# Selective scans of a convolution and Mamba layer pair: dt by one Softplus table, two units at a time, and two small input rings instead of resident column arrays

## The chip, the cores and the metric

The kernel runs on the 8 cores of one Trainium2 chip (two dies of four cores). Four images are computed, two cores to an image: each core gets the image upright or turned by 180 degrees and returns its upper half. The metric is the time of the slowest core in microseconds (us).

## The reference

Two layers, one after the other, on x of shape (4, 192, 128, 128). The first is channel attention with a gated MLP. The second, which holds the part changed here, is a four-direction selective scan:

```
x_dbl = einsum(x_proj_w, xs)              # xs: the image in 4 directions (rows, columns, both reversed)
dts, Bv, Cv = split(x_dbl, [12, 4, 4])
dt = softplus(einsum(dt_proj_w, dts) + dt_proj_b)
A  = -exp(A_log)
h[t] = exp(dt[t] * A) * h[t-1] + dt[t] * Bv[t] * u[t]      # 4 states per channel, 16384 steps
y[t] = sum over states of h[t] * Cv[t]  (+ Ds * u[t])
y = sum of the 4 directions, then layer norm, a gate, a projection, + x
```

## The kernel before

Six functions run one after the other: `attention_statistics`, `attention_and_mlp`, `gate_and_scan_inputs`, `split_and_turn`, `selective_scans`, `output_projection`. The change is in `selective_scans` (and in `layout`, which arranges the weights on the host). It takes the span from about 1968 to 3645 us.

`selective_scans` works in units of 512 steps on 128 lanes: 176 units in all. `scan_units` orders them. Tile 0 holds the last 64 channels twice (forward in the lower 64 lanes, backward in the upper 64); tile 1 holds the first 128 channels. In this text the passes are:

| pass | units | what | y is summed |
|---|---|---|---|
| 1 | 0 to 31 | tile 0, rows, both ways (2 sources) | yes |
| 2 | 32 to 63 | tile 0, columns, both ways (2 sources) | yes |
| 3 | 64 to 79 | tile 1, rows backward, first half | no |
| 4 | 80 to 95 | tile 1, rows backward, second half | yes |
| 5 | 96 to 159 | tile 1, columns forward, then backward | yes |
| 6 | 160 to 175 | tile 1, rows forward | yes |

The work of a unit x, each engine in its own order, written out by hand in a `body` per engine:

- **TensorE (PE)**: `raw_dt` (L2400) projects dt into the one PSUM tile `raw_ps`; `spread_b` (L2418) spreads B over the lanes into `b_ps`, one state per bank, each after the scan of that state in the unit before; `spread_c` (L2418) spreads C; `sum_y` (L2458, in column units of the later passes of a tile also L2454) adds the four states of the unit before into `y_ps`; `sum_final` (L2471) adds tile 0's two directions for the output during pass 3.
- **ScalarE (ACT)**: `e_of` (L2307) takes exp of raw dt, `ln_of` (L2314) takes ln(1 + .) of the clipped exp; `decay` (L2321, four a unit) makes exp(dt * A) into `da`, which has two buffers, so that the decays of unit x+1 wait until unit x-1 is scanned; `copy_c` (L2332, two a unit) moves C out of PSUM; `take_y` (L2337) moves y in column units.
- **VectorE (DVE)**: `clip` (L2060) of the exp, `softplus` (L2217), which takes the larger of raw dt and the ln, and `softplus_tiny` (L2065), which takes the tiny branch; `times_b` (L2224, two a unit, two states each); `scan` (L2238, four a unit); `begin_y` (L2246) or `end_y` (L2256) in the row passes that have them, placed between scans 2 and 3. In single-direction column units (pass 5) `clip` runs on GpSimd instead.
- **GpSimd (POOL)**: `times_u` (L2157), dt times u, two buffers; `times_c` (L2176), h times C.
- **SyncE (SP)** issues all loads. At the start: constants and weights, the first part of u, the row inputs of 3 units (`load_rows`, a ring of 3: four DMAs for a both-ways unit, two for others), the rest of u (8 MB in all), then `load_columns`, which brings `dts_col` (1.5 MB) and `bcs_col` (8 DMAs of 192 KB): the whole column inputs stay resident. After that one refill of the row ring for each row unit, each behind waits on that unit's B and C.

At the change of tiles SP waits for the end of unit 63's inputs, loads new weights and all of u again. ScalarE loads one table set in this function, ahead of the loop.

Of the kernel before, what the change touches and what calls it, by code (L numbers as in the profile page):

```python
# [24 lines left out]
DMA = 16  # L25
# [1830 lines left out]
ROW_DEPTH = 3  # L1856
EXP_CAP = 2.0 ** 63
LOG_MAX = 88.72283
TINY = 2.0 ** -22


RATE_MAX = 2.0 ** 120
DT_MIN = 2.0 ** -113


class Unit:
# [4 lines left out]
    def __init__(self, tile, o, k, passes):  # L1871
# [22 lines left out]
        self.clip_on_pool = self.columns and not self.both  # L1894
# [24 lines left out]
def scan_units():  # L1919
# [6 lines left out]
    gives = begun = added = row = products = 0  # L1926
    slot_loads = [0] * ROW_DEPTH
    for n, x in enumerate(units):
        x.n, x.p = n, n % 2
        x.gives, x.begun, x.added, x.products = gives, begun, added, products  # L1930
        x.row, x.slot = row, row % ROW_DEPTH
# [6 lines left out]
        if not x.columns:  # L1938
            slot_loads[x.slot] += 2 * len(x.sources)
            row += 1  # L1940
        x.slot_loads = slot_loads[x.slot]
# [3 lines left out]
def selective_scans(nc, d):  # L1945

    with ExitStack() as ctx:
# [53 lines left out]
        col_loaded = sem("col_loaded")  # L2001
# [30 lines left out]
        W_DMAS, COL_DMAS, U_CUT = 5, 1 + 2 * SEGMENTS, L // U_CUTS  # L2032
# [6 lines left out]
        def walk(body):  # L2039

            for n, x in enumerate(ALL):
                near = [ALL[m] if 0 <= m < len(ALL) and ALL[m].tile == x.tile else None for m in (n - 1, n + 1, n + 2)]
                body(near[0], x, near[1], near[2])
# [13 lines left out]
        def clip(eng, x):  # L2057

            eng.wait_ge(e_ready, x.n + 1)
            eng.tensor_scalar(ex[:], ex[:], EXP_CAP, DT_MIN, ALU.min, ALU.max).then_inc(clipped, 1)  # L2060

        def softplus_tiny(dve, x):

            dve.wait_ge(dt_max, x.n + 1)
            nc.vector.scalar_tensor_tensor(dt[x.p][:], dt[x.p][:], TINY, ex[:], ALU.max, ALU.min).then_inc(dt_ready, 1)  # L2065

# [3 lines left out]
        def _(sp):  # L2070
# [3 lines left out]
            def load_columns():  # L2074
                sp.dma_start(dts_col[:], d["dts_turned"]).then_inc(col_loaded, DMA)
                for s in range(SEGMENTS):
                    part, s_in_part = divmod(s, SEGMENTS // BC_PARTS)
                    px = slice(s_in_part * STRETCH, (s_in_part + 1) * STRETCH)
                    for e in range(2):
                        at = 2 * ROW_RANK * part + ROW_RANK * e  # L2080
                        sp.dma_start(bcs_col[at:at + ROW_RANK, px], d["bcs"][:, 1, s, e, :, :]).then_inc(col_loaded, DMA)

            def load_rows(x):
                for i, (_, direction, k, _) in enumerate(x.sources):
                    px = slice(k * UNIT, k * UNIT + UNIT)
                    sp.dma_start(dts[x.slot][RANK * i:RANK * (i + 1), :],
                                 d["dts"][direction, 0, :, px]).then_inc(row_loaded[x.slot], DMA)
                    sp.dma_start(bcs[x.slot][ROW_RANK * i:ROW_RANK * (i + 1), :],
                                 d["bcs"][:, 0, k * UNIT // STRETCH, direction // 2, :,
                                          k * UNIT % STRETCH:k * UNIT % STRETCH + UNIT]).then_inc(row_loaded[x.slot], DMA)  # L2090
# [5 lines left out]
            def load_weights(tile):  # L2096
                for dst, name in ((w_row, "w_row"), (w_col, "w_col"), (dt_bias, "dt_bias"), (a_log, "a_log"), (skip, "skip")):
                    sp.dma_start(dst[:], d[name][tile]).then_inc(w_loaded, DMA)

            row_units = [x for x in ALL if not x.columns]  # L2100
            load_weights(0)
            sp.wait_ge(const_ready, 1)
            for n in range(U_CUTS):
# [3 lines left out]
                if n == 0:  # L2107
                    for x in row_units[:ROW_DEPTH]:
                        load_rows(x)
            load_columns()  # L2110
            for x in ALL:
                if x.n == TILE_START:

                    sp.wait_ge(raw_ready, TILE_START)
                    sp.wait_ge(dt_max, TILE_START)
# [23 lines left out]
        def _(pool):  # L2139
            for i in range(ROW_DEPTH):  # L2140
                nc.gpsimd.memset(dts[i][:], 0.0)
                nc.gpsimd.memset(bcs[i][:], 0.0)
# [9 lines left out]
            def times_u(x):  # L2152
# [4 lines left out]
                nc.gpsimd.tensor_tensor(x.shaped(du[x.p][:]), x.shaped(dt[x.p][:]), x.of_u(u),  # L2157
# [31 lines left out]
            def body(before, x, after, later):  # L2189
                if not before:  # L2190
                    halves_ended(ALL[x.n - 1] if x.n else None)
                    times_u(x)
                    if after.clip_on_pool:
                        clip(pool, after)
# [5 lines left out]
                if later and later.clip_on_pool:  # L2200
                    clip(pool, later)
# [7 lines left out]
        def _(dve):  # L2209
# [60 lines left out]
            def body(before, x, after, later):  # L2270
                if not before:
                    start(x.tile)
                    clip(dve, x)
                    softplus(x)
                    softplus_tiny(dve, x)
                    if not after.clip_on_pool:
                        clip(dve, after)
# [13 lines left out]
                if later and not later.clip_on_pool:  # L2291
                    clip(dve, later)
# [6 lines left out]
        def _(act):  # L2299
# [606 lines left out]
```

## Time and profile before

| | us |
|---|---|
| three runs, median (lowest to highest) | 3775.98 (3774.88 to 3781.39) |
| the profiled execution, its own time | 3774.31 |
| its span (slowest core, core 1) | 3772.5 |
| spans of the 8 cores | 3755.8 to 3772.5 |
| mean granted TensorE clock of the cores | 0.851 to 0.855 |

The span is measured from the first to the last instruction; 1.8 us of the execution's own time lie around it. In a row, "busy" is the time in which an engine executes an instruction. Two neighbouring instructions of an engine overlap a little in the records, so that what one adds to a chain (its pitch, start to start of the next) is some 0.08 to 0.1 us below its busy time.

### The profile page before, as it was taken

The numbers are of one execution on the slowest core, as the hardware profiler recorded it, in microseconds if no ns is written. First come the engines' busy times: TensorE is split into PE (matmuls) and PEld (weight loads), VectorE is DVE, ScalarE is ACT, GpSimd is POOL, SyncE is SP. The second block draws the span as 40 slices with busy tenths as digits, with TensorE's granted clock in tenths as the row PEclk, the third lists the DMA queues.
The fourth block names the chain that finished last, engine by engine and source line by source line (L and its number), as shares of the span: only waits on it lengthen the run. The fifth ranks groups of instructions, "written<-read, shape, count | busy, mean of one in ns | idle before, by whom it ended". The sixth has DMA issues, their size and how long they took to land. (4 is left out here: it accounts for less than half of the span.)

```text
span 3772.5 us, 33840 instructions; the slowest of 8 cores (3755.8 to 3772.5 us)
## 1 busy us (share of the span) xinstructions
PE 2808.9 (74%) x8328; PEld 1264.0 (34%) x8328; DVE 3309.5 (88%) x4097; ACT 2299.8 (61%) x3378; POOL 2009.6 (53%) x1427
## 2 busy tenths in 40 slices
PE   6888888368888868877504888777677767776768
PEld 2444444234444433322101222333122334443322
DVE  6999999789989819999714999999899999999968
ACT  5888887335665548877512666666555666666633
POOL 4666665334445447777312666777135555555643
PEclk9999999579999989988656888888678898888879
DMA  3211211133343325543274000000300000000037
GB/s 87 61 57 59 62 56 47 41 78 100 101 105 97 92 73 142 166 120 95 71 104 119 10 10 9 1 1 5 107 17 5 2 1 1 1 1 1 30 86 205
DMA packets 167442, 228.54 MB, mean 61 GB/s; under 512 B 35885, under 2 KB 79597, under 8 KB 164754
## 3 DMA queue, kind: packets, MB, share of 16 engines
q1 hardware_dynamic: 167250, 226.39, 22.9%
q8 instruction: 71, 1.16, 0.1%
q14 instruction: 121, 0.99, 0.1%
HBM read 122.56 MB, written 103.78 MB: 60 GB/s over the span
## 5 line engine op out<-in xcount | busy, mean ns | idle before, releaser
L2238 DVE TENSOR_TENSOR_SCAN d_h<-d_da,d_h,d_b_ps 128x512 f32<-128x512 f32 x680 | 835.4, 1262 | 0.6
L2176 POOL TENSOR_TENSOR d_hc<-d_h,d_hc 128x512 f32<-128x512 f32 (+2 forms) x384 | 632.6, 1647 | 315.2 <-DVE d_h L2238 302.3
L2458 PE MATMUL d_y_ps<-d_hc,d_ident 128*128 128x256 f32 (+1 forms) x1280 | 549.6, 560 | 5.5 <-POOL d_hc L2176 4.4
L2321 ACT ACTIVATE d_da<-d_dt,d_zero,d_a 128x512 f32<-128x512 f32 x704 | 532.6, 805 | 1.9 <-DVE d_dt L2065 1.4
L2157 POOL TENSOR_TENSOR d_du<-d_dt,d_u 128x512 f32<-128x512 f32 x176 | 247.8, 1408 | 418.3 <-DVE d_dt L2065 317.1
L348 DVE SCALAR_TENSOR_TENSOR a_acc_ps<-a_raw,a_wdw,a_acc_ps 96x512 f32<-96x512 f32 x693 | 461.1, 737 | 0.0
L2224 DVE TENSOR_TENSOR d_b_ps<-d_b_ps,d_du 128x1024 f32<-128x1024 f32 x352 | 429.4, 1220 | 0.0
L641 PE MATMUL a_qkv_ps<-a_x,a_wqkv 96*96 96x512 f32 x768 | 395.0, 657 | 0.0
L306 POOL TENSOR_TENSOR a_qc<-a_qc,a_prod 96x512 f32<-96x512 f32 x231 | 293.2, 1269 | 123.2 <-ACT a_prod L526 102.2
L2458 PEld LDWEIGHTS d_y_ps<-d_hc,d_ident 128*128 128x128 f32 x1280 | 276.2, 227 | 169.3 <-issue 127.5
L2418 PE MATMUL d_b_ps<-d_bcs_col,d_sel 96*64 96x512 bf16 (+1 forms) x512 | 156.2, 423 | 217.1 <-DVE d_h L2238 214.4
L2332 ACT COPY d_hc<-d_c_ps 128x512 f32<-128x512 f32 (+2 forms) x320 | 238.5, 745 | 121.1 <-PE d_c_ps L2418 119.9
L1032 DVE SCALAR_TENSOR_TENSOR b_acc_ps<-b_raw,b_wdw,b_acc_ps 96x512 f32<-96x512 f32 x448 | 302.5, 742 | 0.0
L2307 ACT ACTIVATE d_ex<-d_raw_ps,d_dt_bias 128x512 f32<-128x512 f32 x176 | 120.9, 687 | 290.8 <-PE d_raw_ps L2400 228.3
L2314 ACT ACTIVATE d_dt<-d_ex,d_zero 128x512 f32<-128x512 f32 x176 | 127.7, 725 | 231.8 <-DVE d_ex L2060 231.8
L1508 DVE SCALAR_TENSOR_TENSOR c_acc_ps<-c_raw,c_cw,c_acc_ps 96x512 f32<-96x512 f32 x396 | 266.1, 746 | 0.0
L952 POOL TENSOR_TENSOR b_hid_low<-b_hid,b_hid_high 128x512 fp32r<-128x512 f32 x96 | 122.5, 1276 | 250.5 <-ACT b_hid L1071 250.3
L2418 PE MATMUL d_b_ps<-d_bcs,d_sel 96*64 96x512 bf16 (+1 forms) x448 | 119.3, 420 | 166.8 <-DVE d_h L2238 166.1
L526 ACT ACTIVATE a_prod<-a_raw,a_consts,a_wdw 96x512 f32<-96x512 f32 x297 | 233.2, 809 | 5.5 <-ACT a_k_squares L537 5.2
L2400 PE MATMUL d_raw_ps<-d_dts,d_w_row 96*64 96x512 f32 (+1 forms) x224 | 105.8, 745 | 164.9 <-DMA d_bcs<-bcs 155.3
L641 PEld LDWEIGHTS a_qkv_ps<-a_x,a_wqkv 96*96 96x96 f32 x768 | 131.7, 182 | 187.1 <-issue 187.0
L1680 PE MATMUL c_xz_ps<-c_xg,c_w_in 96*96 96x512 f32 x384 | 192.6, 648 | 0.2 <-issue 0.2
(237 smaller groups left out, 5729.2 us busy)
## 6 DMA issues: line engine op xcount, KB each, us to landing
b_raw<-v SPq DMA_DIRECT2D x64, 288.0 KB, 5.7
a_x_in<-in_x SPq DMA_DIRECT2D x32, 384.0 KB, 3.6
x<-a_x SPq DMA_DIRECT2D x32, 384.0 KB, 3.0
v<-a_v_raw SPq DMA_DIRECT2D x32, 384.0 KB, 4.1
b_x<-x SPq DMA_DIRECT2D x32, 384.0 KB, 4.9
x<-b_x SPq DMA_DIRECT2D x32, 384.0 KB, 3.4
y<-b_y SPq DMA_DIRECT2D x32, 384.0 KB, 3.1
c_y<-y SPq DMA_DIRECT2D x32, 384.0 KB
```

The lines of the kernel that those rows point to most:

```text
L306: nc.gpsimd.tensor_tensor(qc[k.p][:, 1], first, prod[(k.c * PTAPS + t) % PRODS][:], ALU.add).then_inc(add_seq, 1)
L348: ins = nc.vector.scalar_tensor_tensor(out if t == 8 else acc_ps[n][:], window, w, acc_ps[n][:], ALU.mult, ALU.add)
L641: last = nc.tensor.matmul(qkv_ps[t % 2][:], wqkv[:, h, t * P:(t + 1) * P], x1[k.p][:, h], start=(h == 0), stop=(h == 1))
L1032: ins = nc.vector.scalar_tensor_tensor(v[k.p][:, h] if t == 8 else acc_ps[h][:], window, w, acc_ps[h][:], ALU.mult, ALU.add)
L1508: ins = nc.vector.scalar_tensor_tensor(acc_ps[h][:], window, w, acc_ps[h][:], ALU.mult, ALU.add)
L2157: nc.gpsimd.tensor_tensor(x.shaped(du[x.p][:]), x.shaped(dt[x.p][:]), x.of_u(u), ALU.mult).then_inc(du_ready, 1)
L2176: nc.gpsimd.tensor_tensor(c, states, c, ALU.mult).then_inc(hc_ready, 1)
L2224: nc.vector.tensor_tensor(b_ps[:, n], b_ps[:, n], du[x.p][:].unsqueeze(1).broadcast_to([LANES, 2, UNIT]), ALU.mult).then_inc(dbu_ready, 1)
L2238: nc.vector.tensor_tensor_scan(x.run(h[x.p][:, n]), x.run(da[x.p][:, n]), x.run(b_ps[:, n]), initial, ALU.mult, ALU.add).then_inc(scanned, 1)
L2321: nc.scalar.activation(da[x.p][:, n], dt[x.p][:], ACT.Exp, scale=a[:, o:o + 1], bias=zero[:, 0:1]).then_inc(da_ready, 1)
L2418: return nc.tensor.matmul(out[lanes], pick.broadcast_to([K, lanes.stop - lanes.start]), moving, start=True, stop=True)
L2458: last = nc.tensor.matmul(out, ident[:], hc_of(x)[:, state], start=(state == 0 and not (x.o and x.columns)), stop=(state == STATES - 1))
```

## The change

Softplus is computed by one ScalarE instruction from the raw dt in PSUM, with `Softplus` of another table set, for two units at a time: in every even unit x, behind its second `copy_c`, ScalarE loads the softplus table, computes units x+2 and x+3, and loads the exp table again. The exp, the clip, the ln, and the two VectorE steps fall away. `dt` has four buffers instead of two. TensorE's `raw_dt` of x+2 keeps its place; that of x+3 goes behind `spread_b` of x+1 and waits until ScalarE has read the one before out of `raw_ps`. At the start of a tile the first two units are done the same way, one behind the other, ahead of the first decay.

The resident column arrays go. Every unit, of rows or columns, loads its dt inputs into a ring of 6 and its B and C inputs into a ring of 4; each ring is refilled behind its own waits. The first 6 and 4 are issued behind the first part of u. The contraction of the projections shrinks from 96 rows to 24 (dt) and 48 (B and C). GpSimd clears 10 small tiles ahead of everything instead of 6.

```
-ROW_DEPTH = 3
+DTS_DEPTH, BCS_DEPTH = 6, 4
...
-        dts_col = sb("dts_col", [K, L // DT_PARTS])
-        bcs_col = sb("bcs_col", [K, L // BC_PARTS], BF16)
...
-        dts = [sb(f"dts{i}", [K, UNIT]) for i in range(ROW_DEPTH)]
-        bcs = [sb(f"bcs{i}", [K, UNIT], BF16) for i in range(ROW_DEPTH)]
+        dts = [sb(f"dts{i}", [2 * RANK, UNIT]) for i in range(DTS_DEPTH)]
+        bcs = [sb(f"bcs{i}", [2 * ROW_RANK, UNIT], BF16) for i in range(BCS_DEPTH)]
...
-        ex = sb("ex", [LANES, UNIT])
-        dt = [sb(f"dt{p}", [LANES, UNIT]) for p in range(2)]
+        dt = [sb(f"dt{i}", [LANES, UNIT]) for i in range(DT_DEPTH)]
...
@@ SyncE
                 if n == 0:
-                    for x in row_units[:ROW_DEPTH]:
-                        load_rows(x)
-            load_columns()
+                    for x in ALL[:DTS_DEPTH]:
+                        load_dts(x)
+                    for x in ALL[:BCS_DEPTH]:
+                        load_bcs(x)
...
-                if not x.columns and x.row + ROW_DEPTH < len(row_units):
-
+                if x.n + DTS_DEPTH < len(ALL):
+                    sp.wait_ge(raw_ready, x.n + 1)
+                    load_dts(ALL[x.n + DTS_DEPTH])
+                if x.n + BCS_DEPTH < len(ALL):
                     sp.wait_ge(b_ready, (x.n + 1) * STATES)
-                    sp.wait_ge(raw_ready, x.n + 1)
                     sp.wait_ge(c_ready, x.gives_after * 2)
-                    load_rows(row_units[x.row + ROW_DEPTH])
+                    load_bcs(ALL[x.n + BCS_DEPTH])
...
@@ VectorE
                 times_b(x, 0)
-                if after:
-                    softplus(after)
                 scan(x, 0)
-                if after:
-                    softplus_tiny(dve, after)
                 times_b(x, 1)
...
                 scan(x, 3)
-                if later and not later.clip_on_pool:
-                    clip(dve, later)
...
@@ ScalarE
+            def softplus(*units):
+                nc.scalar.preload_act_table_set("softplus")
+                for x in units:
+                    act.wait_ge(raw_ready, x.n + 1)
+                    if x.n >= DT_DEPTH:
+                        act.wait_ge(du_ready, x.n - DT_DEPTH + 1)
+                        act.wait_ge(da_ready, (x.n - DT_DEPTH + 1) * STATES)
+                    nc.scalar.activation(dt[x.n % DT_DEPTH][:], raw_ps[:], ACT.Softplus,
+                                         bias=dt_bias[:, x.o:x.o + 1]).then_inc(dt_ready, 1)
+                nc.scalar.preload_act_table_set("natural_log_exp_and_others")
...
-                if after:
-                    ln_of(after)
...
                 copy_c(x, 0)
                 decay(x, 2)
                 decay(x, 3)
-                if later:
-                    e_of(later)
                 if after:
                     decay(after, 0)
                     decay(after, 1)
                 copy_c(x, 1)
+                if latest and x.n % 2 == 0:
+                    softplus(later, latest)
                 if before:
                     take_y(before)
...
@@ TensorE
             def raw_dt(x):
-                wait_inputs(x)
-                pe.wait_ge(dt_max, x.n)
+                pe.wait_ge(dts_loaded[x.dts_slot], x.dts_loads * DMA)
+                pe.wait_ge(dt_ready, x.n)
...
-                if later:
+                if latest and x.n % 2 == 0:
                     raw_dt(later)
                 spread_c(x, 1)
                 if before:
...
                 if after:
                     spread_b(after, 0)
                     spread_b(after, 1)
+                if latest and x.n % 2 == 0:
+                    raw_dt(latest)
                 if 0 <= x.n - TILE_START < OUT_UNITS:
                     sum_final(x.n - TILE_START)
```

## Rows read from the trace of the kernel before

**Rows 1.** The page: busy time, share of span, instructions of each engine.
```profile
PE 2808.9 (74%) x8328; PEld 1264.0 (34%) x8328; DVE 3309.5 (88%) x4097; ACT 2299.8 (61%) x3378; POOL 2009.6 (53%) x1427
```

**Rows 2.** Windows, one per pass: start:end, length, busy per engine, clock, DMA.
```profile
1991.55:2359.70 368.15, 262.53 (x760) 85.19 (x760) 307.63 (x321) 199.53 (x258) 196.26 (x98) 0.81 0.14 34
2359.70:2652.86 293.16, 221.34 (x962) 106.54 (x961) 284.31 (x294) 174.39 (x288) 212.91 (x161) 0.84 0.05 14
2652.86:2793.73 140.87, 97.72 (x157) 23.83 (x158) 136.76 (x146) 77.07 (x113) 20.31 (x16) 0.69 0.19 55
2793.73:2954.72 160.99, 123.73 (x283) 48.54 (x281) 150.79 (x159) 98.52 (x130) 96.24 (x49) 0.83 0.02 6
2954.72:3481.15 526.43, 372.96 (x1279) 212.88 (x1279) 526.43 (x517) 348.38 (x574) 297.50 (x255) 0.88 0.00 1
3481.15:3640.00 158.85, 122.12 (x286) 50.07 (x286) 149.87 (x156) 94.46 (x124) 94.76 (x47) 0.84 0.08 28
```

**Rows 3.** Groups by line, two steps of softplus: count, busy us, mean ns, idle before.
```profile
L2307 ACT ACTIVATE d_ex<-d_raw_ps,d_dt_bias 128x512 f32<-128x512 f32 x176 | 120.9, 687 | 290.8 <-PE d_raw_ps L2400 228.3 <-DVE d_dt L2065 52.1 <-issue 9.6
...
L2060 DVE TENSOR_SCALAR d_ex<-d_ex 128x512 f32<-128x512 f32 x112 | 54.1, 483 | 18.7 <-ACT d_ex L2307 18.7
```

**Rows 4.** Timeline of VectorE in pass 5: start, busy, what.
```profile
3308.12 1.21 DVE L2224 TENSOR_TENSOR d_b_ps<-d_b_ps,d_du 128x1024 f32<-128x1024 f32 x1
3309.23 0.74 DVE L2217 SCALAR_TENSOR_TENSOR d_dt<-d_raw_ps,d_dt_bias,d_dt 128x512 f32<-128x512 f32 x1
3309.89 1.27 DVE L2238 TENSOR_TENSOR_SCAN d_h<-d_da,d_h,d_b_ps 128x512 f32<-128x512 f32 x1
3311.08 0.67 DVE L2065 SCALAR_TENSOR_TENSOR d_dt<-d_dt,d_ex 128x512 f32<-128x512 f32 x1
3311.66 1.23 DVE L2224 TENSOR_TENSOR d_b_ps<-d_b_ps,d_du 128x1024 f32<-128x1024 f32 x1
3312.80 3.61 DVE L2238 TENSOR_TENSOR_SCAN d_h<-d_da,d_h,d_b_ps 128x512 f32<-128x512 f32 x3
```

**Rows 5.** Timeline of ScalarE in pass 5.
```profile
3305.95 1.51 ACT L2321 ACTIVATE d_da<-d_dt,d_zero,d_a 128x512 f32<-128x512 f32 x2
3307.36 0.57 ACT L2332 COPY d_hc<-d_c_ps 128x512 f32<-128x512 f32 x1
3307.82 0.38 ACT L2337 COPY d_y<-d_y_ps 128x256 f32<-128x256 f32 x1
...
3308.90 0.59 ACT L2332 COPY d_hc<-d_c_ps 128x512 f32<-128x512 f32 x1
```

**Rows 6.** Timeline of ScalarE in an earlier stage that changes tables.
```profile
1700.32 1.24 ACT L1595 ACTIVATE c_raw<-c_xz_ps,c_bias_in 96x512 f32<-96x512 f32 x2
1701.66 1.28 ACT L1570 ACT_TABLE_LOAD   x1
1702.95 0.68 ACT L1573 ACTIVATE c_log_var<-c_stat_ps,c_consts 96x512 f32<-96x512 f32 x1
```

**Rows 7.** Timeline of the start of the scans; idle time before in brackets.
```profile
1968.37 0.52 POOL L2142 MEMSET d_bcs<- 96x512 bf16 x1
...
2028.01 0.90 SPq L2088 DMA_DIRECT2D d_bcs<-bcs  x1
...
2047.69 1.98 PE L2400 MATMUL d_raw_ps<-d_dts,d_w_row 96*64 96x512 f32 x4 [42.53 <-DMA d_bcs<-bcs]
...
2053.46 1.08 DVE L2246 SCALAR_TENSOR_TENSOR d_y<-d_u,d_skip_sum,d_y_ps 64x512 f32<-64x512 f32 x1 [45.75 <-PE d_y_ps L2458]
```

**Rows 8.** Timeline in the middle of pass 1.
```profile
2129.49 1.80 PE L2400 MATMUL d_raw_ps<-d_dts,d_w_row 96*64 96x512 f32 x4
...
2133.67 1.10 DVE L2246 SCALAR_TENSOR_TENSOR d_y<-d_u,d_skip_sum,d_y_ps 64x512 f32<-64x512 f32 x1 [0.53 <-PE d_y_ps L2458]
...
2138.68 1.08 PE L2400 MATMUL d_raw_ps<-d_dts,d_w_row 96*64 96x512 f32 x4
```

**Rows 9.** Timeline of TensorE in pass 3: the final sums of one unit.
```profile
2706.38 3.68 PE L2471 MATMUL d_c_ps<-d_y,d_ident 128*64 128x512 f32 x4
```

More of the change, by code:

```diff
@@ L1937, in scan_units @@
         x.gives_after, x.products_after = gives, products
[L1938 to L1941, printed above, removed]
+        dts_loads[x.dts_slot] += len(x.sources)
+        bcs_loads[x.bcs_slot] += len(x.sources)
+        x.dts_loads, x.bcs_loads = dts_loads[x.dts_slot], bcs_loads[x.bcs_slot]
     return units
@@ L2041, in walk @@
             for n, x in enumerate(ALL):
-                near = [ALL[m] if 0 <= m < len(ALL) and ALL[m].tile == x.tile else None for m in (n - 1, n + 1, n + 2)]
-                body(near[0], x, near[1], near[2])
+                near = [ALL[m] if 0 <= m < len(ALL) and ALL[m].tile == x.tile else None for m in (n - 1, n + 1, n + 2, n + 3)]
+                body(near[0], x, near[1], near[2], near[3])
         def c_of(x, q):
@@ L2072, in _, with load_dts, load_bcs @@
             sp.dma_start(sel32[:], d["sel"]).then_inc(sel_loaded, DMA)
[L2074 to L2083, printed above, removed]
-                for i, (_, direction, k, _) in enumerate(x.sources):
[L2085 to L2090, printed above, removed]
+            def load_dts(x):
+                for i, (_, direction, k, _) in enumerate(x.sources):
+                    s, at = divmod(k * UNIT, STRETCH)
+                    if x.columns:
+                        rows = d["dts_turned"][2 * RANK * s + RANK * (direction // 2):, at:at + UNIT][0:RANK]
+                    else:
+                        rows = d["dts"][direction, 0, :, k * UNIT:k * UNIT + UNIT]
+                    sp.dma_start(dts[x.dts_slot][RANK * i:RANK * (i + 1), :], rows).then_inc(dts_loaded[x.dts_slot], DMA)
+            def load_bcs(x):
+                for i, (_, direction, k, _) in enumerate(x.sources):
+                    s, at = divmod(k * UNIT, STRETCH)
+                    sp.dma_start(bcs[x.bcs_slot][ROW_RANK * i:ROW_RANK * (i + 1), :],
+                                 d["bcs"][:, int(x.columns), s, direction // 2, :,
+                                          at:at + UNIT]).then_inc(bcs_loaded[x.bcs_slot], DMA)
             def store(n, rows, k):
@@ L2139, in _ @@
         def _(pool):
-            for i in range(ROW_DEPTH):
+            for i in range(DTS_DEPTH):
                 nc.gpsimd.memset(dts[i][:], 0.0)
+            for i in range(BCS_DEPTH):
                 nc.gpsimd.memset(bcs[i][:], 0.0)
@@ L2187, in halves_ended, with body @@
                     pool.wait_ge(hc_ready, x.products_after)
-            def body(before, x, after, later):
+            def body(before, x, after, later, latest):
                 if not before:
@@ L2268, in start, with body @@
                 dve.wait_ge(skip_ready, t + 1)
-            def body(before, x, after, later):
+            def body(before, x, after, later, latest):
                 if not before:
                     start(x.tile)
[L2273 to L2277, printed above, removed]
                 times_b(x, 0)
-                if after:
-                    softplus(after)
                 scan(x, 0)
-                if after:
-                    softplus_tiny(dve, after)
                 times_b(x, 1)
@@ L2320, in decay @@
                 o = x.o * STATES + n
-                nc.scalar.activation(da[x.p][:, n], dt[x.p][:], ACT.Exp, scale=a[:, o:o + 1],
+                nc.scalar.activation(da[x.p][:, n], dt[x.n % DT_DEPTH][:], ACT.Exp, scale=a[:, o:o + 1],
                                      bias=zero[:, 0:1]).then_inc(da_ready, 1)
@@ L2416, in spread @@
                     out = out.rearrange("p (w h) -> p w h", h=OUT_H)
-                return nc.tensor.matmul(out[lanes], pick.broadcast_to([K, lanes.stop - lanes.start]), moving,
+                return nc.tensor.matmul(out[lanes], pick.broadcast_to([2 * ROW_RANK, lanes.stop - lanes.start]), moving,
                                         start=True, stop=True)
             def spread_b(x, n):
-                wait_inputs(x)
+                pe.wait_ge(bcs_loaded[x.bcs_slot], x.bcs_loads * DMA)
                 if x.n:
@@ L2472, in sum_final, with body @@
                 last.then_inc(final_summed, 1)
-            def body(before, x, after, later):
+            def body(before, x, after, later, latest):
                 if not before:
@@ L2837, in layout @@
     out["skip"] = skip
-    sel = np.zeros((rows_used, 2, 2, 2 * STATES), np.float32)
-    for part in range(2):
-        for e in range(2):
-            for k in range(3):
-                for r in range(2 * STATES):
-                    sel[48 * part + 24 * e + 8 * k + r, part, e, r] = 1
+    sel = np.zeros((2, 3, 2 * STATES, 2, 2 * STATES), np.float32)
+    for i in range(2):
+        for r in range(2 * STATES):
+            sel[i, :, r, i, r] = 1
+    sel = sel.reshape(2 * 3 * 2 * STATES, 2, 2 * STATES)
     out["sel"] = sel
```

114 lines of the change are left out of this document (27 added, 87 removed).

## The prediction

> **What bounds the kernel now.** I read the page first: VectorE is the busiest engine of the whole run, at 88% of the span [rows 1]. An average hides the stage, so I then cut the scans into their six passes and divided each window by its units [rows 2]. The reader is to see two kinds of pass.
>
> In pass 5 VectorE is busy for all 526.43 us: 8.23 us a unit, against 5.83 on TensorE, 5.44 on ScalarE and 4.65 on GpSimd. Pass 2 (8.88 of VectorE a unit; TensorE 6.92, GpSimd 6.65, ScalarE 5.45) and pass 3 (8.55; TensorE 6.11, ScalarE 4.82) are of the same kind. What leaves VectorE there shortens the unit, until the next engine is reached.
>
> In passes 1, 4 and 6, which sum y of whole rows, a unit takes longer than VectorE's work. Pass 1 is 368.15 us, of which 45.75 are one stall [rows 7]; the rest is 10.08 a unit, with VectorE at 9.61 and TensorE at 8.20. Passes 4 and 6 take 10.06 and 9.93, with VectorE at 9.42 and 9.37, TensorE at 7.73 and 7.63. There VectorE waits before `begin_y`, 0.53 us in the unit shown, for TensorE's sums [rows 8]. The chain is scan 3, `times_c`, the sums, `begin_y`, scan 3 of the next unit.
>
> The stall: after 2 units VectorE stands for 45.75 us, as TensorE waits 42.53 us for a B/C load of the fourth unit, issued at 2028.01, read at 2047.69 [rows 7]. In the code its refill stands behind all of u (8 MB) and the column arrays (3 MB).
>
> **The change, part by part.**
>
> *VectorE.* `softplus` and `softplus_tiny` go: by start-to-start times 3309.89 - 3309.23 = 0.66 and 3311.66 - 3311.08 = 0.58 us [rows 4], 1.24 in each of 176 units, 218 us. The clip goes in 112 units: 54.1 us busy, some 44 after overlap [rows 3]. What stays of a unit: 1.11 + 1.19 + 1.14 + 3.53 = 6.97, take 7.0 [rows 4], and with `begin_y` or `end_y` (1.10 busy, some 1.0 in the chain [rows 8]) 8.0. These are the floors.
>
> *ScalarE.* Exp and ln fall away and one Softplus comes. No row has a Softplus; the nearest is the exp that read the same PSUM tile with the same bias, 0.687 us [rows 3], and the decays at 0.76 each [rows 5] bound it from above among 128x512 activations. I take 0.69. New are two table loads for each two units: from the end of the activation before (1700.32 + 1.24 = 1701.56) to the start of the one behind (1702.95) is 1.39 us [rows 6]. Between the two Softplus lies a round trip: the second raw dt may be projected only when the first is read, 1.08 to 1.80 us on TensorE in a two-source unit [rows 8], and some 0.1 for each handover. The burst is 2 x 1.39 + 2 x 0.69 + 1.3 to 1.9 = 5.4 to 6.1 us.
>
> Is it hidden? In pass 5 ScalarE's rest of a unit is four decays (1.41 for two), two copies of 0.46 and a y copy of some 0.28 [rows 5]: 4.02. Two units and a burst take 8.04 + 5.4 to 6.1 = 13.4 to 14.1, against VectorE's 14.0. So ScalarE just keeps up. Nor does order harm much: the burst of an even unit x comes behind the first two decays of x+1, so what it makes late is the third. From the first C copy of x it is 0.46 + 2.82 + 0.46 + burst + 0.28 + 0.46 + 0.70 = 10.6 to 11.3 us to that decay's end. That copy starts 0.78 us behind the unit (3308.90 against 3308.12 [rows 4, 5]), so 11.4 to 12.1. VectorE wants it at 7.0 + 1.11 + 1.19 + 1.14 + 1.18 = 11.6. The wait is 0 to 0.5 per pair. I take 7.1 a unit for pass 5. Without that cover (the decays late by the whole burst) each pair would lose some 5.6 us.
>
> For pass 2 GpSimd adds itself: 6.65 busy a unit [rows 2], plus its handovers, close to the floor; and two sources lengthen the round trip. I take 7.3. In pass 3 ScalarE has no copies, but TensorE's final sums (3.68 us a unit [rows 9]) stand between the spreads of B; the new `raw_dt` of x+3 stands ahead of them in every second unit. From scan 1 of x to the second `times_b` of x+1 VectorE now leaves 3 x 1.18 less one, 1.14 and 1.19, some 4.7 us, and TensorE needs 0.5 + 3.68 + 0.8 = 5.0, with the raw dt some 6.1. Waits of 0.3 and 1.4 in turn: 7.9 a unit.
>
> In passes 1, 4 and 6 the floor of 8.0 is met by TensorE's own 8.20, 7.73 and 7.63. Ahead of the second sum one raw dt falls out of every second unit and the other stays; the burst delays the C copy of odd units, on which the next C spread waits. Bounds are 8.2 (8.0, 8.0) and no gain. I take the middle: 9.1, 9.0 and 8.95. TensorE's time of the same matmuls with 24 and 48 rows of contraction is in no row; I take it unchanged, and the middle leaves half a us on either side.
>
> Of TensorE's clock: pass 1 has a granted 0.81, pass 3 0.69 and pass 5 0.88 of 2.4 GHz [rows 2], a mix of its two levels, and the same four-matmul raw dt took 1.80 and 1.08 [rows 8]. Where the stretch is packed tighter, I assume the same mix.
>
> *The loads.* The 3 MB ahead of the first refills go, and the ring holds 4 units of B/C instead of 3, 6 of dt. The DMA share of the profile stays at or under 0.19 in every pass [rows 2], so transfers are no bound. SP now issues four DMAs for each two-source unit in column passes too, two for others. An issue was 0.90 at its dearest behind a full queue [rows 7], so 3.6 in a unit of 7 or more, and it runs up to four units ahead: nothing. The stall should nearly go: u alone lies ahead, and four units at 9 us pass before the fifth's B/C is wanted, some 36 us. I leave 3 us of it. Four more memsets of 0.52, some 0.47 each, stand ahead of everything: +1.9 [rows 7]. So 45.75 - 3 - 1.9 = 41. What bounds it: from 0 (the queue is as slow as before) to 46.
>
> *Sum.* Pass 1: 32 x (10.08 - 9.1) = 31, and 41 for the stall. Pass 2: 32 x (8.88 - 7.3) = 51. Pass 3: 16 x (8.80 - 7.9) = 14. Pass 4: 16 x (10.06 - 9.0) = 17. Pass 5: 64 x (8.23 - 7.1) = 72. Pass 6: 16 x (9.93 - 8.95) = 16. Together 242. The profiled execution's own time is 3774.3, 1.7 under the median of the runs, so 3774.3 - 242 = 3532, and some 3534 beside that median. All floors at once would give 60 + 60 + 29 + 33 + 79 + 31 + 44 = 336: 3438.
>
> **Rivals.**
>
> *The stall stays* (the fifth unit's load waits behind u as long as the fourth's did). For it: the refill still follows u in SP's order. Against: a quarter less lies ahead of it, and one more unit is in the ring. 3532 + 41 = 3573.
>
> *ScalarE becomes the bound.* Its pair in pass 5 has next to no room (13.4 to 14.1 in 14.0), so anything more in the burst shows in full. If the second raw dt came behind a group of TensorE's other work, as the 3.68 us of [rows 9] in place of the 1.08 assumed, a pair would take 2.6 more: pass 5 comes to 8.15 (gain 5), pass 2 to 8.25 (20), pass 3 to 8.1 (11), passes 1, 4 and 6 to 9.6, 9.5 and 9.5 (15, 9, 7): 67, with the stall's 41 108, so 3666. Against it: the next activation started 1.29 us after a load began [rows 6]. The Trainium skill, page "ScalarE: Activation LUTs", section "What ACT_TABLE_LOAD costs", puts a switch of sets at about 2.66 us, the 1.283 us load and a drain of some 1.38, and its rules for kernel authors say to do all of one set before switching; that speaks against a kernel which now switches 88 times each way. The load agrees with the trace, the drain doesn't show in [rows 6]; by that page each pair would take some 2.5 us more and the sum come to about this rival's 3666 instead of 3532.
>
> *Slower: the burst lies wholly on the path.* Were the first decays of x+1 late by it too, a pair would be VectorE's floor and 5.6: 9.8 a unit in passes 2, 3 and 5 (+29, +16, +100), 10.8 in passes 1, 4 and 6 (+23, +12, +14), 194 less 41: 3927. It decides from 336 / 88 = 3.8 us of the 5.6 exposed in each pair. Against it: two decays and both C copies of the unit stand ahead of the burst, and dt is two units ahead.
>
> **How the numbers follow.** The forecast with its bounds 0.68, the stall 0.10, ScalarE bound 0.14, slower 0.06, and 0.02 that losses between cancel the gain. The likeliest's own range is 3450 (near all floors) to 3600 (no gain in passes 1, 4 and 6, 64 us more). To leave out no more than 2 in 10 the range goes on to ScalarE's case: 3450 to 3670. A measurement of this kernel tells some 0.2%, 8 us, from no change: faster 0.91, same 0.02, slower 0.07.
>
> **What would show it.** VectorE's start-to-start period per unit: near 7.1 in pass 5, 7.3 in pass 2, about 9 in passes 1, 4 and 6. The idle time of 45.75 before the third unit's `begin_y` should be gone, with none of tens of us at the fifth unit. The table loads: 176 of 1.28 in the loop, with the next activation 1.3 to 1.4 behind. The chain in pass 5 should show VectorE with few waits; if scans wait for decays by 2 us a pair, the ScalarE case holds, by 5 the slower one. A Softplus well above 0.8 us, or a TensorE at lower clock throughout, would make the forecast wrong.

## The result, and the profile after

The changed kernel takes 3831.77 us (runs from 3815.72 to 3856.14) against 3775.43 us before: ratio 1.0155, 95% interval 1.0086 to 1.0224. Measured once more (the last experiment below) it took 3826.19 against 3776.12: 1.0104, 1.0048 to 1.016. It is slower by 1.0 to 1.6%, where 3534 had been forecast. Some executions of every kernel are slowed by a lower clock on the cores of a die, in stages that no edit touches too: the clearly slowed ones are left out of the medians and ratios here (with them the medians are 3842.22 for the changed kernel, 3836.69 for rings_small and 3594.64 for pad96_take_y, and the expectations below go by the first two), and since the first profiled execution of the changed kernel lost 30 us that way ahead of the scans, the windows below are from core 2 of its second.

The page's line of engines, against [rows 1]:

```profile
PE 3169.2 (82%) x8328; PEld 1322.0 (34%) x8328; DVE 3075.4 (80%) x3633; ACT 2427.7 (63%) x3378; POOL 1959.1 (51%) x1367
```

VectorE has lost 464 instructions and 234 us, as intended. TensorE executes the same 8328 matmuls and is busy 360 us longer; it is now the busiest engine. In the windows below, summed over the passes, it is busy for 1439 us against the 1200 of [rows 2], 239 us longer.

Next the windows of the six passes, against [rows 2]. Columns: start:end, length, busy of TensorE, weight loads, VectorE, ScalarE and GpSimd, granted clock (a share of 2.4 GHz), share of the DMA engines, GB/s.

```profile
1987.90:2344.83 356.93, 320.02 (x764) 89.60 (x762) 259.62 (x224) 222.38 (x260) 191.16 (x97) 0.70 0.13 30
2344.83:2623.63 278.80, 235.36 (x960) 112.09 (x960) 231.92 (x198) 196.17 (x285) 212.55 (x161) 0.71 0.07 22
2623.63:2774.57 150.94, 110.90 (x159) 23.23 (x159) 114.08 (x97) 88.97 (x115) 21.54 (x17) 0.61 0.18 55
2774.57:2955.80 181.23, 161.75 (x284) 45.41 (x282) 128.38 (x112) 109.24 (x129) 91.63 (x46) 0.68 0.02 5
2955.80:3501.67 545.87, 463.51 (x1278) 219.73 (x1279) 461.86 (x386) 398.31 (x575) 259.39 (x194) 0.70 0.02 6
3501.67:3670.95 169.28, 147.86 (x288) 44.15 (x286) 128.38 (x111) 103.35 (x123) 92.61 (x47) 0.76 0.08 27
```

The reader is to see three things. VectorE's busy time fell in every pass, in pass 5 from 526.43 to 461.86. The granted clock fell in every pass, in pass 1 from 0.81 to 0.70 and in pass 5 from 0.88 to 0.70. And passes 3 to 6 are longer than before; pass 1 is 11 us shorter only because the 45.75 us stall is gone, and pass 2 is 14 shorter where 51 had been forecast.

What VectorE waits for, in the scans of the first profile (total us, times, longest):

```profile
DVE d_b_ps L2187 <- PE d_b_ps L2349: 158.9, 75, 4.5
DVE d_y L2209 <- PE d_y_ps L2389: 146.3, 48, 5.1
DVE d_out_y L2219 <- PE d_y_ps L2389: 36.6, 13, 4.8
...
DVE d_h L2201 <- ACT d_da L2271: 4.8, 2, 2.5
```

All large waits are for TensorE; the decays, of which the prediction was most afraid, are late twice. A pair of units in pass 5 shows how. TensorE first, then ScalarE, then VectorE (start, busy, what, idle time before):

```profile
3304.49 0.90 PE L2349 MATMUL d_b_ps<-d_bcs,d_sel 48*128 48x512 bf16 x2
3306.69 2.04 PE L2335 MATMUL d_raw_ps<-d_dts,d_w_dt 24*128 24x512 f32 x2 [1.30 <-ACT d_dt L2262]
3308.66 1.03 PE L2349 MATMUL d_b_ps<-d_bcs,d_sel 48*128 48x512 bf16 x2
3309.49 0.63 PE L2349 MATMUL d_c_ps<-d_bcs,d_sel 48*128 48x256 bf16 x2
3311.28 1.19 PE L2385 MATMUL d_y_ps<-d_y,d_ident 128*128 128x256 f32 x2 [1.16 <-ACT d_y L2287]
3312.27 1.91 PE L2389 MATMUL d_y_ps<-d_hc,d_ident 128*128 128x256 f32 x4
...
3318.16 1.03 PE L2389 MATMUL d_y_ps<-d_hc,d_ident 128*128 128x256 f32 x4
3319.12 1.12 PE L2335 MATMUL d_raw_ps<-d_dts,d_w_dt 24*128 24x512 f32 x2
```

```profile
3304.56 1.28 ACT L2256 ACT_TABLE_LOAD   x1
3305.86 0.69 ACT L2262 ACTIVATE d_dt<-d_raw_ps,d_dt_bias 128x512 f32<-128x512 f32 x1
3308.77 0.69 ACT L2262 ACTIVATE d_dt<-d_raw_ps,d_dt_bias 128x512 f32<-128x512 f32 x1 [2.22 <-PE d_raw_ps L2335]
3309.47 1.28 ACT L2264 ACT_TABLE_LOAD   x1
3310.77 0.37 ACT L2287 COPY d_y<-d_y_ps 128x256 f32<-128x256 f32 x1
```

```profile
3300.02 1.23 DVE L2187 TENSOR_TENSOR d_b_ps<-d_b_ps,d_du 128x1024 f32<-128x1024 f32 x1 [2.21 <-PE d_b_ps L2349]
...
3307.13 1.20 DVE L2187 TENSOR_TENSOR d_b_ps<-d_b_ps,d_du 128x1024 f32<-128x1024 f32 x1
...
3317.09 1.23 DVE L2187 TENSOR_TENSOR d_b_ps<-d_b_ps,d_du 128x1024 f32<-128x1024 f32 x1 [2.21 <-PE d_b_ps L2349]
```

VectorE's two units take 3307.13 - 3300.02 = 7.11 and 3317.09 - 3307.13 = 9.96 us: one at the floor that was forecast, the next 2.85 above it. TensorE stands 1.30 us for the first Softplus and 1.16 us for the copy of y (`take_y`), which ScalarE now does behind the burst of table loads and Softplus; and between and behind these the same four-matmul sum takes 1.91 us, where a little later it takes 1.03. These are two suspects: **the clock** (theory A) and **the y copy's place** (theory B).

Theory A: TensorE's matmuls with 24 and 48 rows of contraction instead of 96 are granted less of the clock, which makes all its matmuls longer, those of unchanged shape too. Theory B: TensorE idles behind ScalarE's burst and is late for that reason alone. A rival to both: the price is in the switches of tables.

### The profile page after: what moved, and what is told of

Read it like the earlier page. It is cut to its first block and busy times, and to the rows that moved or that the text cites. A ratio compares the mean times of both kernels' runs of the same rounds, so it can differ in the third digit from the quotient of the medians.

```text
span 3854.4 us, 33951 instructions; the slowest of 8 cores (3808.3 to 3854.4 us)
## 1 busy us (share of the span) xinstructions
PE 3169.2 (82%) x8328; PEld 1322.0 (34%) x8328; DVE 3075.4 (80%) x3633; ACT 2427.7 (63%) x3378; POOL 1959.1 (51%) x1367
## 5 line engine op out<-in xcount | busy, mean ns | idle before, releaser
L2149 POOL TENSOR_TENSOR d_hc<-d_h,d_hc 128x512 f32<-128x512 f32 (+2 forms) x384 | 623.9, 1625 | 699.5 <-DVE d_h L2201 616.9
L2389 PE MATMUL d_y_ps<-d_hc,d_ident 128*128 128x256 f32 (+1 forms) x1280 | 687.7, 679 | 5.4 <-POOL d_hc L2149 3.1
L2187 DVE TENSOR_TENSOR d_b_ps<-d_b_ps,d_du 128x1024 f32<-128x1024 f32 x352 | 427.1, 1213 | 175.7 <-PE d_b_ps L2349 158.9
L2271 ACT ACTIVATE d_da<-d_dt,d_zero,d_a 128x512 f32<-128x512 f32 x704 | 515.7, 806 | 0.4
L2335 PE MATMUL d_raw_ps<-d_dts,d_w_dt 24*64 24x512 f32 (+1 forms) x480 | 274.6, 854 | 191.3 <-DMA d_dts<-dts 108.5
L2389 PEld LDWEIGHTS d_y_ps<-d_hc,d_ident 128*128 128x128 f32 x1280 | 319.1, 267 | 250.8 <-issue 206.9
L2349 PE MATMUL d_b_ps<-d_bcs,d_sel 48*64 48x512 bf16 (+1 forms) x960 | 269.1, 471 | 84.2 <-DVE d_h L2201 79.4
L2262 ACT ACTIVATE d_dt<-d_raw_ps,d_dt_bias 128x512 f32<-128x512 f32 x176 | 120.9, 687 | 188.1 <-PE d_raw_ps L2335 187.0
L1680 PE MATMUL c_xz_ps<-c_xg,c_w_in 96*96 96x512 f32 x384 | 222.4, 734 | 0.0
L2349 PE MATMUL d_c_ps<-d_bcs,d_sel 48*64 48x256 bf16 (+3 forms) x768 | 201.3, 398 | 1.1 <-ACT d_hc L2282 0.8
L2349 PEld LDWEIGHTS d_b_ps<-d_bcs,d_sel 48*64 48x64 bf16 (+1 forms) x960 | 59.6, 110 | 392.4 <-issue 377.7
```

What stands on the lines that cost most here:

```text
L2149: nc.gpsimd.tensor_tensor(c, states, c, ALU.mult).then_inc(hc_ready, 1)
L2187: nc.vector.tensor_tensor(b_ps[:, n], b_ps[:, n], du[x.p][:].unsqueeze(1).broadcast_to([LANES, 2, UNIT]), ALU.mult).then_inc(dbu_ready, 1)
L2271: nc.scalar.activation(da[x.p][:, n], dt[x.n % DT_DEPTH][:], ACT.Exp, scale=a[:, o:o + 1], bias=zero[:, 0:1]).then_inc(da_ready, 1)
L2335: last = nc.tensor.matmul(raw_ps[lanes], w_dt[:, direction, lanes], moving[:, ::-1] if backwards else moving, start=True, stop=True)
L2349: return nc.tensor.matmul(out[lanes], pick.broadcast_to([2 * ROW_RANK, lanes.stop - lanes.start]), moving, start=True, stop=True)
L2389: last = nc.tensor.matmul(out, ident[:], hc_of(x)[:, state], start=(state == 0 and not (x.o and x.columns)), stop=(state == STATES - 1))
```

## The experiments

**Rows back to 96 (pad96).** The tiles, the weights and the selectors get zero rows up to 96; nothing else differs from the changed kernel.

```
...
-        dts = [sb(f"dts{i}", [2 * RANK, UNIT]) for i in range(DTS_DEPTH)]
-        bcs = [sb(f"bcs{i}", [2 * ROW_RANK, UNIT], BF16) for i in range(BCS_DEPTH)]
+        dts = [sb(f"dts{i}", [K, UNIT]) for i in range(DTS_DEPTH)]      # K = 96
+        bcs = [sb(f"bcs{i}", [K, UNIT], BF16) for i in range(BCS_DEPTH)]
...
```

> The changed kernel with its dt and B/C tiles, dt weights and selectors filled with zero rows to 96, so that each projection contracts over 96 rows as before, and nothing else changed. Theory A (rows): the granted clock fell because the matmuls use 24 and 48 rows of the array instead of 96, and the slow clock is what costs. Then the clock of pass 5 goes from 0.70 back to about 0.85, the pair of units there from 17.07 us to 15 or less, and the time to 3700 or less. Theory B (order): the burst of table loads holds up the y copy of ScalarE and through it the queue of TensorE, whose idle time then lowers the clock. Then nothing moves by more than 0.5% from 3842 and the clock of pass 5 stays at 0.70.

Measured 3645.28 us, ratio 0.9649 (0.9611 to 0.9688): 181 to 187 us from zero rows. Its passes 1 and 5:

```profile
1987.64:2270.12 282.48, 226.79 (x764) 75.86 (x760) 260.12 (x224) 221.49 (x260) 191.41 (x97) 0.96 0.17 38
...
2829.91:3373.17 543.26, 430.16 (x1278) 245.27 (x1279) 460.80 (x386) 398.06 (x575) 259.17 (x194) 0.71 0.02 6
```

Pass 1 goes from 0.70 to 0.96 and loses 74 us. Pass 5 keeps its clock (0.71, where theory A had it near 0.85) and its length: the time came out as theory A has it, but there something else holds the clock.

**The y copy ahead of the burst (take_y_first).** Rows stay at 24 and 48.

```
+                if before:
+                    take_y(before)
                 if latest and x.n % 2 == 0:
                     softplus(later, latest)
-                if before:
-                    take_y(before)
```

> The changed kernel with ScalarE's y copy of the unit before put ahead of the burst of table loads and Softplus, and nothing else changed. Theory B: TensorE's idle 1.16 us ahead of the first y matmul (L2385) goes, the matmuls behind it start some 2 us earlier, and passes 2 and 5 (96 units) gain 1 to 2.2 us a pair: 50 to 100 us, 3740 to 3790. Theory A: the slow clock stays, and the time stays within 25 us of 3842.

Measured 3795.79 us, 1.0057 (1.0028 to 1.0085): 30 to 36 us under the changed kernel's two medians, between the two forecasts. The 1.16 us wait of TensorE is gone, but pass 5 gains next to nothing: 8.59 us a unit at clock 0.65 on core 3, which begins the scans at 1988.10, and 8.37 at 0.70 on the slowest core. The order alone does not explain the loss.

**The rings without the Softplus, with 96 and with 24 and 48 rows (rings_96, rings_small).** Both are the kernel before, with its exp, clip and ln, and with the two rings in place of the column arrays; they differ in the rows alone.

```
-        dts_col = sb("dts_col", [K, L // DT_PARTS])
-        bcs_col = sb("bcs_col", [K, L // BC_PARTS], BF16)
...
+        dts = [sb(f"dts{i}", [K, UNIT]) for i in range(DTS_DEPTH)]           # rings_96: K = 96
+        dts = [sb(f"dts{i}", [2 * RANK, UNIT]) for i in range(DTS_DEPTH)]    # rings_small
...
```

> The kernel before with only the loads changed: rings of 6 and 4 for every unit in place of the resident column arrays, contraction over 96 rows kept by zero rows; softplus by exp, clip, ln and VectorE as before. Both theories: the stall of 45.75 us goes, the rest of the units keeps its periods (8.2 in pass 5, 8.85 in pass 2): 3725 to 3740.

> As the one before, but the contractions over 24 and 48 rows as in the changed kernel. Theory A: the granted clock of the passes falls from 0.81 to 0.88 to about 0.7 without any Softplus on ScalarE, TensorE's sums get longer in passes 1, 4 and 6, and the time is 30 us or more above that of the kernel with 96 rows. Theory B: the same as with 96 rows within 10 us, and the same clock.

Measured 3728.14 us (0.9867, 0.9821 to 0.9914) and 3832.23 us (1.015, 1.01 to 1.0199). Nothing of the Softplus is in either, and the rows alone cost 104 us. Pass 5 of the one and of the other:

```profile
2908.65:3435.09 526.44, 371.73 (x1279) 213.92 (x1279) 526.44 (x516) 348.50 (x574) 297.00 (x255) 0.87 0.02 7
```

```profile
2964.06:3534.80 570.74, 518.08 (x1279) 237.74 (x1279) 529.85 (x516) 350.73 (x574) 296.95 (x255) 0.65 0.02 6
```

TensorE's 1279 instructions go from 371.73 to 518.08 us busy. VectorE's are nearly unchanged (526.44 and 529.85), but VectorE no longer fills the pass. One group of each over the whole run, by line and shape (count, busy, mean ns, idle before), a sum of y whose shape is 128 rows in both:

```profile
L2436 PE MATMUL d_y_ps<-d_hc,d_ident 128*128 128x512 f32 x512 | 311.6, 740 | 2.8 <-POOL d_hc L2169 1.6 <-issue 1.1
```

```profile
L2436 PE MATMUL d_y_ps<-d_hc,d_ident 128*128 128x512 f32 x512 | 369.2, 861 | 2.8 <-POOL d_hc L2169 1.6 <-issue 1.1
```

740 ns with the neighbours at 96 rows, 861 with them at 24 and 48: the neighbours' rows slow a matmul that is not changed. A simpler rival would be that a matmul with fewer rows takes longer by itself. The raw dt matmuls, which have 24 rows in rings_small and 96 in rings_96, speak against it (shortest, median and longest, in ns):

```profile
L2382 PE MATMUL d_raw_ps<-d_dts,d_w_dt x480: 587/826/1217, 1986.4 to 3682.7; 24*64 24x512 f32 x86, 24*128 24x512 f32 x74
L2382 PE MATMUL d_raw_ps<-d_dts,d_w_dt x480: 590/643/1193, 1986.3 to 3569.0; 96*64 96x512 f32 x86, 96*128 96x512 f32 x74
```

The shortest and the longest are nearly alike; only more of them are long. This is theory A, shown without the Softplus. The rings themselves are worth 3772.93 - 3728.14 = 45 us, which is the stall.

**Both repairs, and which tile counts (pad96_take_y, pad_dt96_take_y, pad_bc96_take_y, pad128_take_y).** All have the y copy first; 96 rows for both inputs, for dt alone, for B and C alone, and 128 for both.

```
...
-        w_dt = sb("w_dt", [2 * RANK, DIRS, LANES])
...
-        dts = [sb(f"dts{i}", [2 * RANK, UNIT]) for i in range(DTS_DEPTH)]
+        w_dt = sb("w_dt", [96, DIRS, LANES])       # dt alone
...
+        dts = [sb(f"dts{i}", [96, UNIT]) for i in range(DTS_DEPTH)]
...
```

> The changed kernel with both repairs: contractions over 96 rows by zero rows, and ScalarE's y copy ahead of the burst. If the two faults are separate (rows lower the clock in passes 1, 4 and 6; the late y copy stops TensorE in passes 2 and 5): the pairs of pass 5 go from 17.07 us to about 15.3, the size seen in undisturbed pairs of the kernel with the y copy ahead, 32 x 1.8 = 57 us there and some 12 in pass 2, so 3575 (3555 to 3600). If the rows' repair already holds all there is: 3625 or more.

> The same, but only the dt projection over 96 rows; B and C over 48. If the dt matmuls (480 of fp32) carry the effect, the time is within 20 us of the one with both at 96, and the clock of pass 1 is 0.85 or more. If the B and C spreads (1728 of bf16) carry it, the clock of pass 1 stays near 0.67 and the time near 3796.

> The same, but only the B and C spreads over 96 rows; dt over 24. The mirror of the one before: near the kernel with both at 96 if B and C carry the effect, near 3796 with a clock of 0.67 in pass 1 if dt does; in between if each counts by its share.

> The same with all contractions over 128 rows. If the clock rises with the rows in use, the passes still below full clock at 96 rows (pass 3 at 0.69, pass 2 at 0.81) gain and the time is 10 us or more under that with 96 rows. If 96 rows are enough: the same within 8 us.

| rows of dt, of B and C | median us | ratio to before (95%) |
|---|---|---|
| 24, 48 (take_y_first) | 3795.79 | 1.0057 (1.0028 to 1.0085) |
| 96, 48 | 3661.13 | 0.9679 (0.9638 to 0.9719) |
| 24, 96 | 3613.14 | 0.9552 (0.9508 to 0.9595) |
| 96, 96 | 3552.22 | 0.9389 (0.933 to 0.9448) |
| 128, 128 | 3528.64 | 0.936 (0.9285 to 0.9436) |

Either input alone brings more than half of it (135 and 183 us), both together 244, so neither carries it alone and their gains overlap. With the order mended pass 5 profits too: 464.06 us at 0.86 with 96 rows, where pad96 had 543.26 at 0.71. At 96 rows the earlier y copy is worth 3645 - 3552 = 93 us in all, 79 of them in pass 5. From 96 to 128 rows come another 24. The six passes with 128 rows:

```profile
1992.19:2275.39 283.20, 228.62 (x764) 75.86 (x760) 260.31 (x223) 221.29 (x260) 191.60 (x97) 0.96 0.16 38
2275.39:2518.80 243.41, 190.08 (x962) 98.87 (x962) 229.12 (x198) 194.21 (x286) 213.09 (x161) 0.94 0.09 27
2518.80:2662.57 143.77, 94.51 (x158) 21.58 (x158) 113.83 (x97) 88.63 (x115) 21.52 (x17) 0.79 0.17 57
2662.57:2799.23 136.66, 101.94 (x284) 40.78 (x282) 128.66 (x113) 107.86 (x129) 91.82 (x46) 0.98 0.03 7
2799.23:3262.62 463.39, 334.19 (x1278) 197.63 (x1278) 454.32 (x387) 391.53 (x575) 258.49 (x192) 0.93 0.03 8
3262.62:3399.62 137.00, 102.39 (x287) 42.65 (x287) 128.59 (x112) 102.57 (x124) 94.88 (x48) 0.98 0.10 33
```

VectorE is the bound again in pass 5: 454.32 of 463.39 us. Its waits for the spreads of B and for the sums of y, over the scans:

```profile
DVE d_b_ps L2187 <- PE d_b_ps L2349: 41.4, 24, 3.9
DVE d_y L2209 <- PE d_y_ps L2389: 20.7, 36, 2.0
```

158.9 and 146.3 us had stood there in the changed kernel. This version beats both kernels.

**128 rows with the y copy left behind the burst (pad128).** The changed kernel with zero rows, and nothing else.

> The changed kernel with contractions over 128 rows by zero rows, the y copy left behind the burst as in the change. If the order fault is separate from the rows: pass 5 keeps pairs of some 17 us and a clock near 0.75, and the time is 50 to 75 us above the 3529 of the kernel with both repairs (3580 to 3605). If a full array makes the order harmless: within 15 us of 3529.

Measured 3536.04 us, 0.9359 (0.9335 to 0.9383), against 3528.64 with the copy first (0.936, 0.9285 to 0.9436): no difference that can be told, since the kernel before, run beside each, moved by 6 us between the measurements too (3772.93 to 3779.30). Had the fault of order been a cost of its own, 3580 to 3605 was expected. TensorE's waits for the y copy over the scans (total us, times, longest), in pad96 and in pad128:

```profile
PE d_y_ps L2385 <- ACT d_y L2287: 66.5, 46, 1.9
PE d_y_ps L2385 <- ACT d_y L2287: 80.5, 46, 1.9
```

The waits are no shorter with 128 rows. Yet with pass 5 at 0.93, as it is here, a unit takes 7.33 us in spite of them; with 96 rows it was 0.71 and 8.49. So the wait is hardly a cost of its own: it costs where the clock is low behind it.

**The rings with 128 rows and the old softplus (rings_128).**

> The kernel before with rings for every unit, softplus by exp, clip, ln and VectorE as before, contractions over 128 rows. The third point of the row series without Softplus (24 and 48 rows: 3837, 96 rows: 3728). If the clock follows the rows: clock of pass 1 from 0.85 to 0.95, its units from 10.08 us to VectorE's 9.6, some 15 us each in pass 1 and 8 in passes 4 and 6, so about 3695 to 3710. If 96 rows were enough: 3728 within 8. Its distance to 3529 is then what Softplus on ScalarE with the earlier y copy is worth: some 170.

Measured 3710.39 us, 0.9841 (0.9791 to 0.9891), at the upper edge of what was expected: pass 1 reached a clock of 0.91 and 9.93 us a unit, not 0.95 and 9.6. Without the Softplus the series of rows is 3832, 3728, 3710: past 96 rows there is little to get while VectorE is the bound. The Softplus is worth 3710 - 3536 = 174 us at 128 rows.

**Without the loads of tables (no_table_loads).** pad128_take_y without the 176 loads in the loop; in place of Softplus stands a scaled Relu, so that dt has other values.

```
-                nc.scalar.preload_act_table_set("softplus")
...
-                    nc.scalar.activation(dt[x.n % DT_DEPTH][:], raw_ps[:], ACT.Softplus,
+                    nc.scalar.activation(dt[x.n % DT_DEPTH][:], raw_ps[:], ACT.Relu, scale=1.0 / 64,
...
-                nc.scalar.preload_act_table_set("natural_log_exp_and_others")
```

> The kernel with 128 rows and the earlier y copy, with the 176 table loads of the loop left out and Softplus replaced by a scaled Relu of the exp table's set, so that dt has other values. If the loads are hidden under VectorE, as forecast for pass 5 (0 to 0.5 us a pair exposed): 3529 within 25 us. If they are on the path in part: 1 us or more of each of 88 pairs, 3440 or less.

Measured 3499.28 us, 0.9263 (0.9238 to 0.9288): 29 us under pad128_take_y, just outside the 25 expected if the loads are hidden and far from the 3440 if they are not, for loads that take 176 x 1.28 = 226 us on ScalarE. Half of the 29 is pass 3 (143.77 to 128.92), a quarter pass 5 (463.39 to 455.89). The rival with the switches is worth a small part of what was lost.

**The changed kernel once more (after_again).**

> The changed kernel as it is, once more. The profiled execution of it had a granted clock of 0.74 to 0.78 over its cores and lost 30 us ahead of the scans, in code that the change does not touch; two of its other executions had 0.78 to 0.80. If the low clock ahead of the scans belongs to the change, it is there again, the scans begin near 2021 us and the median stays near 3842. If it was that execution alone, the scans begin near 1992, the clock of the cores is 0.78 to 0.80, the median is 3810 to 3835 and the ratio to before 1.010 to 1.016. In both cases the passes of the scans should keep their periods (11.4 us a unit in pass 1, 9.2 in pass 2, 8.5 in pass 5, each within 0.4) if it is the contraction of 24 and 48 rows that lowers the clock there; were those periods owed to the disturbed execution, they would come down towards the 8.8 and 7.7 of passes 1 and 2 with 96 rows.

Measured 3826.19 us, 1.0104 (1.0048 to 1.016). On core 2 the stages ahead of the scans are as before (the scans begin at 1987.90; the mean clock of its die is 0.79, as expected, that of the other 0.77) and the passes take 11.15, 8.71, 9.43, 11.33, 8.53 and 10.58 us a unit. Pass 2 alone moved by more than the 0.4 allowed: 9.24 in the first execution, so a third of its distance to the 7.7 with 96 rows was not the change's. The other periods stayed, and with them the low clock in the scans; it is the change's, the one ahead of the scans is not.

## Why the prediction was wrong

In us for each pass; the forecast is the length in [rows 2] less the gain of the sum:

| pass | before | forecast | changed kernel | 128 rows, y copy first |
|---|---|---|---|---|
| 1 | 368 | 296 | 357 | 283 |
| 2 | 293 | 242 | 279 | 243 |
| 3 | 141 | 127 | 151 | 144 |
| 4 | 161 | 144 | 181 | 137 |
| 5 | 526 | 454 | 546 | 463 |
| 6 | 159 | 143 | 169 | 137 |
| sum | 1648 | 1406 | 1683 | 1407 |

**The step that failed** is "TensorE's time of the same matmuls with 24 and 48 rows of contraction is in no row; I take it unchanged", with "Where the stretch is packed tighter, I assume the same mix". It was a term with no row, put at nothing with half a us a unit in passes 1, 4 and 6 as its only margin, though [rows 8] showed that the same matmuls could take 1.08 or 1.80 us. The runs show 104 us for it alone (rings_small against rings_96) and 181 to 187 with the Softplus beside it (the changed kernel against pad96), 290 to 296 with 128 rows (against pad128). The warning was in the text ("a TensorE at lower clock throughout would make the forecast wrong"), but no chance and no price went with it; the slower rival was another mechanism, and its mark, decays late, is not in the trace.

The Trainium skill, page "TensorE: Matmul & The Clock Gate", section "What's actually happening", says that the gate follows how busy TensorE has been. This case's trace does not bear that out if busy is read as the profile's busy time: rings_small is busy for 518.08 of 570.74 us in pass 5 at 0.65, rings_96 for 371.73 of 526.44 at 0.87. The same page, section "LDWEIGHTS (loading the stationary operand)", says that the rows of contraction do not change the time of a weight load. The trace agrees (the weight loads of raw dt take 127 to 333 ns with 24 rows in rings_small, 132 to 338 with 96 in rings_96), but that rule doesn't reach what happened here, where the rows changed the granted clock of everything around them.

**Left out**: the y copy behind the burst is in the sum as 0.28 us of ScalarE's time, but not that TensorE's next sum waits for it. That wait is in the trace, 1.16 us in the pair shown. Putting the copy first is worth 30 to 36 us at 24 and 48 rows, 93 at 96, and 7 at 128, which cannot be told from nothing.

**VectorE: right.** The units of 7.1 us are there, every second one in the changed kernel, most of them with 128 rows. **ScalarE: right.** By line in the changed kernel:

```profile
L2262 ACT ACTIVATE d_dt<-d_raw_ps,d_dt_bias 128x512 f32<-128x512 f32 x176 | 120.9, 687 | 188.1 <-PE d_raw_ps L2335 187.0
L2256 ACT ACT_TABLE_LOAD x88 | 112.9, 1283 | 2.0 <-DVE d_a L2229 0.5
```

Softplus takes 687 ns, as assumed from [rows 3]. In the burst the activation behind a load starts 1.30 us after it (3304.56, 3305.86), as in [rows 6]. The drain of some 1.38 us that the Trainium skill, page "ScalarE: Activation LUTs", section "What ACT_TABLE_LOAD costs", puts beside the load is not in the trace, and without the loads the time fell by 29 us for 88 pairs, 0.33 a pair, where the prediction's estimate from that page was some 2.5. The wait of 0 to 0.5 us per pair was sized rightly.

**The stall: right.** Forecast 41 us, measured 45 (rings_96). The first `begin_y`, which stands in the second unit and not, as the prediction has it, in the third, waits 3.35 us in the changed kernel, where [rows 7] has 45.75.

```profile
2042.66 1.08 DVE L2209 SCALAR_TENSOR_TENSOR d_y<-d_u,d_skip_sum,d_y_ps 64x512 f32<-64x512 f32 x1 [3.35 <-PE d_y_ps L2389]
```

**Pass 3: mis-sized.** 7.9 us a unit forecast, 8.99 with 128 rows at clock 0.79. One pair there, TensorE and VectorE of pad128_take_y:

```profile
2598.45 2.04 PE L2335 MATMUL d_raw_ps<-d_dts,d_w_dt 128*128 128x512 f32 x2 [1.65 <-ACT d_dt L2262]
2600.43 3.68 PE L2402 MATMUL d_c_ps<-d_y,d_ident 128*64 128x512 f32 x4
2604.04 1.13 PE L2349 MATMUL d_b_ps<-d_bcs,d_sel 128*128 128x512 bf16 x3
```

```profile
2604.99 1.23 DVE L2187 TENSOR_TENSOR d_b_ps<-d_b_ps,d_du 128x1024 f32<-128x1024 f32 x1 [3.93 <-PE d_b_ps L2349]
```

The second raw dt first waits 1.65 us for the Softplus to read the one before; then come its own 2.04 and the sums' 3.68, and the spread is 3.93 us late where 1.4 was forecast. I had put the raw dt ahead of the sums and forgotten that it waits there itself.

That the sum with 128 rows (1407) meets the forecast (1406) is in part luck: passes 3 and 5 were 17 and 9 us too low, passes 1, 4 and 6 together 26 too high.

**Still open**: what in the rows the chip counts. Only 24, 48, 96 and 128 were tried, nothing between. Zeros were as good as data (pass 5 at 0.87 in rings_96, whose added input rows are zero, and at 0.88 in the kernel before, whose arrays hold the inputs of other units there), so it is not the values of the added inputs; the weights of the added rows were zero in every run. Whether the table loads' cost in pass 3 would go if the second raw dt stood behind the final sums was not tried.

## What to carry to other kernels

A matmul with fewer rows of contraction is not free because it has the same columns: here it lowered the granted clock for every matmul around it, and zero rows up to 128 took the kernel from 3832 to 3536 us. Where a change touches the shapes of TensorE's operands, bound its time by rows at the lower clock too (here 518 us against 372 in one pass) before calling its work unchanged. When a burst is put into an engine's order, list everything that comes behind it, and who waits for each.

## What the runs showed of the hardware

The same instructions of TensorE (1279 in pass 5) took 518 us with 24 and 48 rows at a granted clock of 0.65, 372 with 96 at 0.87 and 350 with 128 at 0.92 (rings_128, where 1258 of the 1279 are recorded); each is a mix of the levels of 1.2 and 2.4 GHz, and a raw dt matmul takes from 587 to 1217 ns with 24 rows, from 592 to 1190 with 128. And the clock and the waits feed each other: behind idle time the same sum of y took 1.91 us instead of 1.03, and the fault of order that leaves this idle time cost 93 us at 96 rows, with pass 5 at 0.71 instead of 0.86, and nothing that can be measured at 128, where the waits are as long.
